# Copies in rows of 8192 bytes, routing of the last image in its own phase, expert passes two phases behind the routing

## What was changed

Each copy is written as 96 by 2 rows of 8192 bytes, which interleaves the two halves of its 192 rows. `EXPERT` goes from 3 to 2, so tile `m` is processed in phase `m+2`. GpSimd issues a gather between its two pooling pieces of the phase. The scores and ranks of the last image are computed at the end of its own phase on VectorE, and TensorE and ScalarE take its steps in a matching order.

```diff
-RANKED, EXPERT = 1, 3
+RANKED, EXPERT = 1, 2
@@ sync
-                sp.dma_start(out[r, :], patches[r, :]).then_inc(copied[n][q], 16)
+                sp.dma_start(out[r, :].rearrange("(b a) w -> a b w", b=2),
+                             patches[r, :].rearrange("(b a) w -> a b w", b=2)).then_inc(copied[n][q], 16)
@@ gpsimd
                 if t + 1 < B:
-                    for p in POOL_PIECES:
-                        pool_piece(t + 1, p)
+                    pool_piece(t + 1, POOL_PIECES[0])
                 if 0 <= r < B:
                     gather(r)
+                if t + 1 < B:
+                    pool_piece(t + 1, POOL_PIECES[1])
@@ scalar
+                if a == B - 1:
+                    scores(a)
                 if 0 <= m:
                     hidden2(m)
-                if a < B:
+                if a < B - 1:
                     scores(a)
@@ vector
-                ranks = 0 <= r < B
+                ranks = 0 <= r < B - 1
+                if a == B - 1:
+                    mean(a)
                 if m > 0:
                     refine(m - 1, 1)
                 if ranks:
                     own_scores(r)
                     compare(r, (0, 1))
-                if a < B:
+                if a < B - 1:
                     mean(a)
@@ vector
-                if ranks:
+                if 0 <= r < B:
                     indices(r)
                 if n < B:
                     pool_piece(n, DVE_PIECES[2])
                 if n + 1 < B:
                     pool_piece(n + 1, 0)
                     first_mean(n + 1)
+                if a == B - 1:
+                    own_scores(a)
+                    compare(a, range(NRB))
+                    places(a)
@@ tensor
                 a, r, m = t, t - RANKED, t - EXPERT
+                if r == B - 1:
+                    find(r)
                 if 0 <= m:
                     turn(m, 0)
@@ tensor
-                if 0 <= r < B:
+                if 0 <= r < B - 1:
                     find(r)
+                if a == B - 1:
+                    own_scores(a)
                 if 0 <= m:
                     depthwise(m)
                     conv2(m, 0)
-                if a < B:
+                if a < B - 1:
                     own_scores(a)
```

## What the kernel has to compute

```python
v = _gn(x)                                     # group norm, 32 groups
pooled = v.reshape(b, c, gh, 4, gw, 4).mean(axis=(3, 5))
r1 = silu(bn(conv2d(pooled, rw1), rg1, rb1))   # 128 -> 32
scores = sigmoid(conv2d(r1, rw2) + rbias2).reshape(b, 576)
top_vals, top_idx = top_k(scores, 144)
sel = take_along_axis(patches(v), top_idx)     # (8*144, 128, 4, 4)
y = pixel_unshuffle(sel, 2)
y = silu(bn(conv2d(y, ew1), eg1, eb1))         # 512 -> 64
y = silu(bn(conv2d(y, dww, groups=64, pad=1), dwg, dwb))
y = bn(conv2d(y, ew2), eg2, eb2)               # 64 -> 512
refined = pixel_shuffle(y, 2) * top_vals
out = x + scatter(refined, top_idx)
```

## The kernel as it stood

| what | us |
| --- | --- |
| median of 3 runs (260.12 to 260.55) | 260.2 |
| the profiled execution's own time | 262.64 |
| its span | 260.8 |
| DVE busy | 145.0 |
| ACT busy | 148.3 |
| PE busy | 156.8 |
| POOL busy | 80.5 |
| gathers, issue to landing, min / median / max | 6.3 / 13.8 / 38.0 |
| scatters, issue to landing, min / median / max | 4.5 / 8.7 / 45.9 |

### One profiled run, no edit

How to read it: one execution, slowest core, us unless ns; L and a number is a source line. 1 busy time by engine, 2 the same in 40 slices (tenths; PEclk the granted TensorE clock), 3 DMA queues, 4 the chain that set the end, 5 groups by cost and what they waited for, 6 DMA issues and landing times. The chain is left out here.

```text
span 260.8 us, 2465 instructions
## 1 busy us (share of the span) xinstructions
PE 156.8 (60%) x780; PEld 101.6 (39%) x780; DVE 145.0 (56%) x339; ACT 148.3 (57%) x195; POOL 80.5 (31%) x94
## 2 busy tenths in 40 slices
PE   0011214627547895987987698698978005776760
PEld 0010112415433743645564574546655005444430
DVE  3974889798498379678937973840662100030321
ACT  2861999989585779886965886613150002233310
POOL 0050563933910841581193128403000100050101
PEclk9999999999999657756755775757595755599997
DMA  7999999999999999999999999999999999688303
GB/s 265 424 432 424 430 441 388 403 394 436 445 348 486 403 388 447 428 405 440 405 444 393 450 423 348 315 368 354 358 372 338 338 366 369 281 273 374 123 40 161
DMA packets 7932, 95.98 MB, mean 368 GB/s; under 512 B 1136, under 2 KB 1136, under 8 KB 2160
## 3 DMA queue, kind: packets, MB, share of 16 engines
q1 hardware_dynamic: 5328, 76.96, 74.0%
q0 software_dynamic: 2592, 18.88, 18.7%
HBM read 86.39 MB, written 47.19 MB: 512 GB/s over the span
## 5 line engine op out<-in xcount | busy, mean ns | idle before, releaser
L318 ACT ACTIVATE junk<-x,neg_first 128x1536 uint8<-128x1536 f32 x48 | 75.1, 1566 | 20.4 <-DVE neg_first L409 9.3
L398 DVE TENSOR_REDUCE pooled<-x 128x96 f32<-128x1536 f32 x34 | 58.4, 1742 | 18.5 <-DMA x<-in_x 18.2
L492 DVE SCALAR_TENSOR_TENSOR sel<-pairs,coef,sel 128x1024 f32<-128x1024 f32 x18 | 22.6, 1280 | 59.4 <-PE pairs L648 59.4
L342 ACT ACTIVATE sel_t<-pairs,shift,rstd 128x1024 f32<-128x1024 f32 (+7 forms) x32 | 24.6, 827 | 42.8 <-PE pairs L617 42.8
L617 PE MATMUL pairs<-small,sel 128*128 128x128 f32 x144 | 28.9, 370 | 18.2 <-DMA sel<-in_patches,index 15.1
L286 POOL TENSOR_TENSOR sum<-x 128x768 f32<-128x768 f32 x14 | 25.3, 1810 | 38.9 <-issue 31.4
L617 PEld LDWEIGHTS pairs<-small,sel 128*128 128x128 f32 x144 | 25.0, 202 | 29.5 <-DMA sel<-in_patches,index 18.2
L451 DVE SCALAR_TENSOR_TENSOR beaten<-score,small,order 128x576 uint8<-128x576 f32 (+1 forms) x40 | 31.7, 814 | 0.3
L627 PE MATMUL hid<-sel_t,small 128*64 128x256 f32 x144 | 27.2, 545 | 6.1 <-ACT sel_t L342 6.1
L648 PE MATMUL pairs<-w,h 64*128 64x512 f32 x72 | 29.0, 900 | 0.0
L255 POOL DMA_INDIRECT sel<-in_patches,index x9 | 9.1, 1008 | 56.5 <-DMA out_x<-sel,index 44.8
(11 more groups left out here) (68 smaller groups left out, 182.8 us busy)
## 6 DMA issues: line engine op xcount, KB each, us to landing
out_x<-in_patches SPq DMA_DIRECT2D x24, 1536.0 KB, 61.3
x<-in_x SPq DMA_DIRECT2D x21, 1536.0 KB, 43.2
x<-in_x SPq DMA_DIRECT2D x6, 768.0 KB, 7.9
sel<-in_wide SPq DMA_DIRECT2D x1, 768.0 KB, 13.7
small<-in_small SPq DMA_DIRECT2D x1, 656.0 KB, 12.3
sel<-in_patches,index POOLq DMA_INDIRECT x9, 13.8
out_x<-sel,index POOLq DMA_INDIRECT x9, 8.7
```

Source lines behind the costliest of these rows:

```text
L318: nc.scalar.activation(junk[:, p % 2, :], X[n % SLOTS][:, p * PC_PIX:(p + 1) * PC_PIX], ACT.Square, bias=neg_first[:, n % 2:n % 2 + 1], ac ...
L342: done = nc.scalar.activation(sel_t[:, :, :, j, part].rearrange("c r i s -> c i r s"), pairs[:, j, :, :].rearrange("c i (r s) -> c i r s", ...
L398: nc.vector.tensor_reduce(pooled[:, n % 2, p * PC_P:(p + 1) * PC_P].rearrange("c (g w) -> c g w", w=GH), X[n % SLOTS][:, p * PC_PIX:(p + 1 ...
L492: nc.vector.scalar_tensor_tensor(out=v, in0=pairs[:, j], scalar=coef[:, m:m + 1], in1=v, op0=ALU.mult, op1=ALU.add).then_inc(refined, 1)
```

## On the chip

Run time went up by 2.0%.

The changed kernel took 266.55 us (median of 10 runs), the kernel before 260.84 us in the same sessions. The ratio is 1.020, with a 95% interval from 1.0151 to 1.0248: slower, by about 2%. A few executions of both kernels fell in a slower state, and the ratio is that of the fast ones alone. The two traces hence show only 1.6 us of the loss, but they show large movements that nearly cancel.

The account below looks back on a forecast made before the run. The DMA engines were to bound the kernel: 4.2 MB moved ahead add 11 us, so copies end near 238 us; two scatters add 8 us and smaller rows about 3 us, giving 249 us, range 242 to 257.

Parts of the forecast that it names:

- Copies in small rows give the gathers a larger share: On the DMA engines, 8 KB copy packets give a gather about three times the share: about 15 us instead of 46.
- Its packet size: Size of the copies' packets in the kernel before, taken from packet counts as about 24 KB.
- The smaller rows cost about 3 us: On the copies' queue, if 8 KB rows cost 3% of the rate, 37.7 MB lose about 3 us.
- Passes one phase earlier issue scatters 2 and 3 some 22 us sooner: Expert passes: two scatters issued some 22 us sooner, so gathers of tiles 7 and 8 no longer wait for a buffer.
- The passes of tiles 6 to 8: Last three expert passes, at 11 to 15 us each, could end near 235 us.
- The last image's indices come 6 us earlier: Last image's routing, brought into its own phase, gives its indices about 6 us earlier.
- The end is then the DMA engines' bound near 249 us: At the kernel's end, earlier passes uncover the DMA bound: 249 us, 11 less than before.
- The rival: TensorE before the image's mean: late gather delays statistics and loads some 5 us a phase; slower copies, 264 us; slower 0.10.

## Review

### Why the prediction was wrong

The prediction gave 249 us; the kernel took 266.55. The main cause of the slowdown is that the expert pass moved to two phases behind the routing, while TensorE takes the gathered tile's transposes before the mean of the phase's image. The gather takes 11 us to land, and TensorE was ready for tile 1 only 7 us after its gather had been issued; in the one phase that it has, the gather is issued too late. TensorE stood still for 30.8 us in six waits, and the last image's statistics moved from 168 to 196 us. Issuing five of these gathers 8 to 10 us earlier in their phases, all else kept (they read the row numbers of the tile before), gave 246.5 us; putting the passes back to three phases behind gave 249.1 us. The sum of the prediction had no term for this wait.

- **Copies in small rows give the gathers a larger share: right.** The longest scatter went from 45.9 to 16.8 us, with 15 us foretold. Its packet size was wrong: the copies had packets of 48 KB, by the growth of the count by 160 for each copy, not 24 KB. The prediction gave to the copies all packets that were not loads; with 32 for each copy, about 850 of the 5328 are neither, and the profile counts 1136 packets under 512 B. The Trainium skill, DMA: Bandwidth & Descriptors, section Queues, rings and completion order, says that a DMA engine takes turns between its queues a whole packet at a time, and means by a packet several descriptors. The traces agree in direction only: with the copies in smaller packets, and nothing else changed, the longest gather fell from 38.0 to 15.1 us. How many rows stood in a turn, no run here shows.
- **The smaller rows cost about 3 us: wrong, harmlessly.** The queue's packets took 193.3 us in all with the rows alone changed, 193.0 us before, so the term of 3 us is zero within what the profile resolves.
- **Passes one phase earlier issue scatters 2 and 3 some 22 us sooner: wrong, and this is where the forecast failed.** It kept the length of the phases as before. Scatter 2 came at 155.5 instead of 164.3 us and scatter 3 at 182.4 instead of 181.1, because phases of about 22 us became 24 to 30 us. The passes of tiles 6 to 8 were to end near 235 us, and the last scatter was issued at 256.8 us. The gathers needed no such help: with the rows alone, the last two started at 195.7 and 197.4 us instead of 203.5 and 227.8.
- **The last image's indices come 6 us earlier: only relative to its statistics.** From the last `rstd` to the last indices it took 28.0 us before and 21.2 us after. But they came at 217.3 us instead of 196.1, as everything ahead was late. With the passes put back to three phases they came at 193.7 us, and the time was that of the kernel with the rows alone: nothing was left to gain there, since the DMA engines were full up to 235 us of 248.
- **The end is then the DMA engines' bound near 249 us: right, but for other kernels.** The kernel with the rows alone took 249.2 us, with the last copy as what the last scatters waited for. The changed kernel never got there: its passes ended the kernel, and DMA share fell from slice 36 on.
- **The rival was named and priced too cheaply in chance.** The prediction said that a late gather before the mean would cost about 5 us a phase and end at 264 us, with slower copies as a second part. The waits were 10.2 and then 3.6 to 5.7 us, so its mechanism was right. That its time came near 266.55 us was partly luck, as the copies were not slower and the faster landing paid most of the delay back. Its chance of 0.10 should have been far larger: the profile before already gave 13.8 us as the median landing. The gather of tile 1 was issued at 70.7 us, and TensorE's mean of the next phase began at 71.4 us. From the timelines of GpSimd and TensorE in the kernel before:

```profile
70.69 1.00 POOL L255 DMA_INDIRECT sel<-in_patches,index  x1 [0.16 <-issue]
...
71.44 0.58 PE L568 MATMUL misc<-sums,small 128*128 128x1 f32 x2 [2.37 <-ACT junk_sums L324]
```

Why only 2%, when the statistics came 28 us late: the faster landing paid most of it back. The gather of tile 6 was issued 27 us later but landed in 12 instead of 38 us, so the last three passes began at 219.3 instead of 217.8 us. The change of two phases alone, without small rows and with the gather behind both poolings, took 296.8 us. How the difference of 30 us to the changed kernel divides between the rows, the gather's place and the last image's order was not measured.

The granted clock is no separate cause. The first wait of 10.2 us fell in a stretch at clock 1.00 (2.4 GHz; 0.50 would be 1.2 GHz), and the mean clock was 0.74 in the changed kernel and 0.80 with the earlier gathers, but over the last five phases TensorE was busy for nearly the same time (94.4 and 94.7 us), while those phases took 130.7 and 113.4 us.

### What to carry to other kernels

Before a consumer is moved a phase closer to its transfer, set the transfer's time from issue to landing against the time from its issue to the consumer's place in its engine's program order, and look at what stands behind the consumer there. A change of many parts is best priced part by part: here one part won 11 us and another turned that into a loss. A DMA share near 100% does not mean that a delay in compute is free, when part of the traffic is work that merely fills the gaps.

### What was not expected of the hardware

The copies in packets of 48 KB and of 8 KB took the queue the same time (193.0 and 193.3 us for its 76.96 MB, loads included), but the other queue's landing times hung on them: up to 45.9 us for 1.05 MB beside the large packets, up to 20.3 us beside the small ones when nothing else was changed. An estimate from these rows: if a tile's 128 rows lie evenly on 16 engines, at the queue's 24.9 GB/s for each engine, strict turns row by row would give about 18 and 5 us. Beside the small packets the gathers took 10.9 to 15.1 us, two to three times that. Beside the large ones they took 6.3 to 38.0 us, with a median of 13.8, so more than half of them are below the estimate and the longest is at twice of it. Strict turns row by row hence fit neither; which rule lies behind it stays open.

Passes two phases behind, with five gathers early, took 246.5 us, and three phases behind 249.1 us. As ratios to the kernel before, 0.9475 and 0.9556 from different sessions, their intervals overlap, so a gain over three phases is not shown. Whether a legal order of the work can have it was not tried: the earlier gathers read the row numbers of another tile.
